# A four-stage transformer block on one core: the last two experts' weight copies on ScalarE placed behind the first tiles of the second expert network

**Profile.** The page is one execution under the profiler, slowest core; times in us unless marked ns, Lnnn a source line. Parts: engine busy times, 40 slices in busy tenths (PEclk is TensorE's granted clock), DMA queues, the critical chain, the costliest instruction groups (busy, mean ns, idle before and its releaser), DMA issues. The chain is left out here.

```text
span 513.7 us, 8174 instructions
## 1 busy us (share of the span) xinstructions
PE 429.8 (84%) x2827; PEld 345.3 (67%) x2827; DVE 329.7 (64%) x778; ACT 246.9 (48%) x542; POOL 135.3 (26%) x138
## 2 busy tenths in 40 slices
PE   1675999768779988899988999778898669999996
PEld 0333444436569777798778897667897457778885
DVE  0889167653888557996569984588422255555884
ACT  1123388533559546496472885451452244444331
POOL 5625000002501027001153010532157630000640
PEclk9997799797889999999999999989998869999998
DMA  6994400018000000000000000122032522211230
GB/s 164 314 349 85 65 1 0 1 33 258 1 1 1 2 2 0 1 2 1 1 1 1 1 1 1 32 71 83 1 113 103 165 72 82 92 65 52 82 105 20
DMA packets 27768, 31.19 MB, mean 61 GB/s; under 512 B 5104, under 2 KB 25120, under 8 KB 27472
## 3 DMA queue, kind: packets, MB, share of 16 engines
q1 hardware_dynamic: 23328, 23.92, 14.6%
q0 software_dynamic: 4400, 6.75, 5.8%
HBM read 25.68 MB, written 7.60 MB: 65 GB/s over the span
## 5 line engine op out<-in xcount | busy, mean ns | idle before, releaser
L1647 DVE RECIPROCAL egh<-egh 128x256 bf16<-128x256 bf16 x44 | 76.6, 1742 | 7.4 <-ACT egh L842 7.4
L1285 PE MATMUL bank<-kv,probs 128*128 128x65 f32 x512 | 64.1, 269 | 2.0 <-DVE ctxn L1755 1.9
L1285 PEld LDWEIGHTS bank<-kv,probs 128*128 128x128 f32 x512 | 62.2, 191 | 2.8 <-ACT probs L922 1.7
L922 ACT ACTIVATE probs<-bank 128x512 f32<-128x512 f32 x64 | 37.4, 590 | 25.9 <-PE bank L1268 25.1
L1728 DVE TENSOR_REDUCE negm<-bank 128x2 f32<-128x512 f32 x64 | 41.3, 685 | 4.1 <-PE bank L1242 3.9
L1242 PE MATMUL bank<-Kh,Qs 128*128 128x256 f32 x128 | 32.0, 340 | 12.5 <-DVE negm L1728 6.0
L838 ACT ACTIVATE gu_all<-bank 128x512 bf16<-128x512 f32 x44 | 26.1, 594 | 33.0 <-PE bank L1080 32.9
L1264 PE MATMUL bank<-Qs,Kh 128*128 128x256 f32 x128 | 41.4, 323 | 0.0
L666 POOL TENSOR_SCALAR veps<-mv 128x2 f32<-128x2 f32 x12 | 2.7, 227 | 146.3 <-DVE mv L1479 146.3
L1268 PE MATMUL bank<-negmT,ident_r 128*128 128x256 f32 x128 | 36.3, 284 | 3.6 <-ACT negmT L912 3.6
L1445 PEld LDWEIGHTS bank<-W,hTs 128*128 128x128 f32 x210 | 29.4, 197 | 13.6 <-DVE hTs L1882 7.7
(11 more groups left out here) (212 smaller groups left out, 959.6 us busy)
## 6 DMA issues: line engine op xcount, KB each, us to landing
xs<-f3A SPq DMA_DIRECT2D x1, 2432.0 KB, 10.1
xin<-xs SPq DMA_DIRECT2D x19, 128.0 KB, 2.1
ys<-y SPq DMA_DIRECT2D x19, 128.0 KB, 2.0
w_q<-in_wq SPq DMA_DIRECT2D x2, 1024.0 KB, 13.8
w_o<-in_woT SPq DMA_DIRECT2D x1, 2048.0 KB, 11.6
w_in<-in_L_ffn_Wg SPq DMA_DIRECT2D x8, 256.0 KB, 3.9
w_in<-in_L_ffn_Wu SPq DMA_DIRECT2D x8, 256.0 KB, 2.7
w_in<-in_L_ffn_Wd SPq DMA_DIRECT2D x8, 256.0 KB, 2.9
```

Source lines behind the costliest of these rows:

```text
L922: done(act.activation(flat(pT[:, n % 3]), bank1(b, FILL_ST + h)[:], ACT.Exp), "p_ready")
L1285: ins = pe.matmul(bank_v(b, h // 2)[:, at:at + DC + 1], pT[:, n % 3, lt, t * P:(t + 1) * P], kv[:, b * T + lt], start=(lt == 0), stop=(lt ...
L1647: done(dve.reciprocal(eg[:, j], eg[:, j]), "e1")
```

**Old kernel.**

| | us |
|---|---|
| median of 3 runs | 512.51 |
| the profiled execution | 515.46 |
| its span, first to last instruction | 513.7 |
| TensorE busy | 429.8 (84%) |
| VectorE busy | 329.7 (64%) |
| ScalarE busy | 246.9 (48%) |
| GpSimd busy | 135.3 (26%) |

**Task.**

```
x = x + tanh(g_xattn[1]) * L1_xattn(layernorm(x), ctx_512, ...)
x = x + tanh(g_ffn[1])   * L1_ffn(layernorm(x), Wr, Wg, Wu, Wd)

def L1_ffn(hidden, Wr, Wg, Wu, Wd):          # 8 experts, 2 chosen for a row, hidden 256, inner 256
    logits = hidden @ Wr
    top, selected = top_k(logits, 2);  probs = softmax(top)
    for e in range(8):
        w_e = where(selected == e, probs, 0).sum(-1)
        g = clip(silu(hidden @ Wg[e]), -7, 7)
        out += ((g * (hidden @ Wu[e])) @ Wd[e]) * w_e
```

**Change tried.** The order in `run_all` is altered for the last stretch, and two of SyncE's row loads are moved.

- The copies of expert 6's weights go behind step 1 of `tiles`, those of expert 7 behind step 2. Before, both stood ahead of step 0.
- The head of batch 3 has its first piece behind step 4, its second behind step 5, its third behind step 6. Before, these stood behind steps 0, 1 and 2.
- The row loads of tiles 4 and 5 stand behind weight load 21, ahead of weight loads 22 and 23. Before, they stood behind load 23.

```
@@ run_all
         take(w)
         take(a, 4)
     take(a, None)
+    take(t, 3)
+    take(w)
     take(t)
-    take(w, None)
-    take(t)
+    take(w)
+    take(t, 2)
     take(heads[3])
     take(t)
     take(heads[3])
@@ SyncE
             for k in range(18, 3 * NE):
                 load_w1(k)
-            for i in range(NXIN, 6):
-                load_x(i)
+                if k == 21:
+                    for i in range(NXIN, 6):
+                        load_x(i)
```

**Outcome.** The kernel now needs 1.4% less time.

The changed kernel ran in 504.87 to 510.98 us, median 506.7 of six, against 513.28 of six runs of the kernel before: ratio 0.9856, 95% interval 0.9815 to 0.9898. That is 6.6 us faster and less than 2%. The forecast was 506.2. The profiled execution spans 505.1 us, 8.6 less than that of before.

A forecast was written before the change was run, and what follows sets the result against it. TensorE idled 6.36 us because ScalarE's early weight copies held up tile 0. A gain of 7.1 us less 0.8 for the clock gives 6.3: 515.46 becomes 509.2 profiled, less 2.95 for the median, 506.2 us; range 502.6 to 510.0.

The forecast's parts named there:

- the new wait: TensorE before down(2), with ScalarE held by loads 22 and 23 for expert 7's copies: 1.9 us, between 0 and 3.
- Left where they stood: Row loads 4 and 5 behind load 23 would be issued at 412, and TensorE would wait some 4 us.
- The sum: From turn_x(3) on TensorE, gate_up(10) starts at 434.95 against 442.05: 7.1 us earlier if the clock stays full.
- batch 3's head: Its work on TensorE is moved, not removed: 1.7 us together, plus 0.3 for normalisation and split amid dense steps.
- The transposes: Batch 3's four transposes on TensorE, in its head: 0.5 us at full clock.
- the router's matmuls: Short matmuls of batch 3's router on TensorE: 0.8 us.
- The router's chain on VectorE: Batch 3's router work on VectorE, costing TensorE 0.34 us.
- The 0.3 added for the normalisation and split in dense steps: Allowance for batch 3's normalisation and split, now amid dense steps: 0.3 us, between 0 and 1.
- The stall before down(0): TensorE waits after gate_up(2) for the trailing part of hTs(0), due at about 409.5: 0.4 us.
- the rival with the longer half clock: After the new stall, 3.4 to 7 us of tiles run at 1.2 GHz: gain 2.5 to 5 us, 507.5 to 510, chance 0.25.
- a fall behind the new wait: TensorE's clock drops to half for one 3.4 us stretch: 0.8 us charged, between 0 and 1.7.
- ScalarE's ring: ScalarE stands in load, copy and split for weights not needed before gate_up(6), holding up tile 0; 6.36 us idle before turn_h(0).

The follow-up runs named there:

- six windows: Changed kernel with six weight windows instead of four: median 502.35 us of four, ratio to before 0.9817; run again, 502.59 of six, ratio 0.9818.
- the second comparison: Changed kernel unaltered, run once more beside two six-window versions: median 504.67 us of six against 511.77 before, ratio 0.9881.
- row loads left in place: Changed kernel with the row loads of tiles 4 and 5 left behind weight load 23: median 508.68 us of ten, ratio to before 0.9946.
- row loads alone moved: Kernel before with only the two row loads moved ahead of weight loads 22 and 23: median 511.69 us of ten beside 511.71, ratio 1.0004.
- small filling: Kernel before with 12 extra matmuls of 512 columns ahead of turn_h(0), results not used: median 512.26 us of ten, ratio 1.001.
- head early: Changed kernel with batch 3's head two steps earlier, behind steps 2, 3 and 4: median 508.15 us of ten, ratio to before 0.9967.
- six windows in the kernel before: Kernel before with six weight windows instead of four: median 513.34 us of ten, ratio 1.0014.
- only expert 7's copies later: Changed kernel with expert 7's copies behind step 3, batch 3's head behind steps 5, 6, 7: median 505.08 us of four, ratio to before 0.9868.

**Why the prediction was right.**

**The mechanism and its order held.** turn_h(0) no longer waited; the new wait was at down(2) and behind ScalarE's wait for matrices 22 and 23, 2.17 us where 1.9 was forecast; the loads were issued at 410.33 and 411.59 (410.4 and 411.7 forecast) and gate_up(3)'s tanh came at 415.08 (415.2). With six windows the wait vanished, and with it 2.1 us in the medians. That the last weights weren't needed early is shown by the changed kernel: its last split ended at 416.5, and gate_up(7) started at 425.06.

**The row loads.** "Left where they stood ... TensorE would wait some 4 us": 4.50 us. That their move costs nobody anything is shown by the kernel with these loads alone.

**The sum.** From turn_x(3) at 407.27 I had gate_up(10) 27.7 us later; it took 433.96 - 407.24 = 26.7, before 34.8. So the forecast of 7.1 for the full clock measured 8.1. The largest mis-sized term is batch 3's head, 2.0 us forecast, 1.4 measured. The transposes cost 0.44 us instead of 0.5 (gate_up(5) to (6), beyond 2.85) and the router's matmuls 0.58 instead of 0.8 (gate_up(6) to (7)). The router's chain on VectorE cost 0.35, as forecast (gate_up(7) to (9), beyond twice 2.85, with a wait of 0.71 before down(6)). The 0.3 added for the normalisation and split in dense steps were nothing. The stall before down(0), 0.4 us, was 0.1; the step from turn_x(3) to gate_up(2), 0.6 us, was 0.35; the new wait was 2.2 instead of 1.9.

A slip in the rival with the longer half clock: 7.1 less 1.7 to 3.4 less 1 is 2.7 to 4.4 us, not 2.5 to 5.

**The nearness of the number.** Forecast 506.2, measured 506.7: this is in part luck. For the profiled execution the same sum gave 509.2, and it took 506.92, 2.3 us less: 0.8 since the clock stayed up behind the wait, 1.0 by the terms above, 0.5 behind gate_up(10). The forecast then took off 2.95 us, by which the profiled execution of the kernel before lay above its median; in the changed kernel it lay only 0.2 above. The two errors cancel. Against the 8.1 us in the profile the medians show 6.6 and, in the second comparison, 7.1.

**The clock.** I charged 0.8 us, between 0 and 1.7, for a fall behind the new wait. It was both: none in the first profile, with TensorE busy 1.39 of the 3.4 us around the wait, and one in the second, which cost 1.2 us. The rows below are stretches of the two; the fall shows as 0.50 in the last.

```profile
413.60:417.00 3.40, 1.39 (x6) 0.78 (x5) 1.40 (x4) 2.05 (x7) 3.32 (x5) 1.00 0.85 257
417.00:420.50 3.50, 3.28 (x20) 2.69 (x21) 2.06 (x7) 1.32 (x4) 0.51 (x1) 1.00 0.25 77
```

```profile
413.00:414.00 1.00, 0.72 (x3) 0.72 (x4) 0.55 (x2) 0.00 (x0) 0.63 (x1) 0.54 0.10 33
414.00:415.00 1.00, 1.00 (x7) 1.00 (x6) 0.00 (x0) 0.03 (x1) 0.00 (x0) 0.50 0.00 0
```

The same wait, the same order, two outcomes. What decides between them stays open. The rule of the Trainium skill, "TensorE: Matmul & The Clock Gate", Part 1, that an idle TensorE is put to 1.2 GHz, is borne out by the second and by the waits of 3.7 to 6.4 us in the kernel before, row loads left in place, row loads alone moved, small filling, head early, and six windows in the kernel before; not by the first.

**What I didn't see.** One is above: stores of y behind the waiting loads on SyncE, 0.8 us, which shows once the longer wait is gone. The other is larger. I took the order of ScalarE as the one cause of the late tile 0 and the move of batch 3's head as a matter of 0.3 us. The head's move is a condition of the gain. (A kernel with the head alone moved was not run; what it would give by itself is open.) In the kernel before, GpSimd's six splits and rstd end some 2 us after the last copy and hold the transposes; the earlier trace rows show this chain, and I read it only as ScalarE's ring. Taking the ring away without moving the head gives nothing (six windows in the kernel before), and moving the copies with the head too early gives back 3.5 us. For the new order I did look at this chain: rstd at 417.7, the normalisation not before 419, so no wait; measured 417.5 and 419.9. What I didn't see is that it also held the kernel before, and what it would cost with the head less far behind.

**What to carry to other kernels.**

When an engine that copies weights also serves the first tiles, issue the copies behind the tiles that don't need them, and look at every wait queued behind the last copy, on other engines too: here it was a norm factor on GpSimd and two row loads on SyncE, and each of them left in place takes about half of the gain. A ring of load, copy and split through few windows runs at the pace of its slowest wait; two more windows were worth 2 us, some 0.7 of it because a load that waits for a window also holds up the stores queued behind it (24.6 us from turn_x(3), against 25.3 with only expert 7's copies later). Removing one of two waits that end close together shows nothing, so a null result doesn't clear the one that was removed. And before a stretch of two profiles is compared, look at the granted clock inside it: here 1.7 of the 9.7 us lay in two groups of matmuls that the change doesn't touch.

**What the runs showed of the hardware.**

Executions of one kernel differ by more than most steps here, and their mean granted clock goes with it: with batch 3's head early, six executions took 507.65 to 508.20 us at 0.949 to 0.952, the other four 512.19 to 513.18 at 0.935 to 0.939. A profile is one draw of that. Its stretch of work between two fixed points can be compared, its span hardly: the spans of the changed kernel in two profiles were 505.1 and 502.4, with the longer stretch (34.9 against 32.0) in the shorter of the two.
